# Post-norm attention and expert layer on eight cores: x reloaded in float32 in every pass, last head's turned copies all on ScalarE, rescale factors in three operations

**Profile.** The page is one execution under the profiler, slowest core; times in us unless marked ns, Lnnn a source line. Parts: engine busy times, 40 slices in busy tenths (PEclk is TensorE's granted clock), DMA queues, the critical chain, the costliest instruction groups (busy, mean ns, idle before and its releaser), DMA issues.

```text
span 3177.5 us, 61560 instructions; the slowest of 8 cores (3167.4 to 3177.5 us)
## 1 busy us (share of the span) xinstructions
PE 2916.5 (92%) x20032; PEld 1554.8 (49%) x20032; DVE 2200.2 (69%) x4160; ACT 2105.7 (66%) x3858; POOL 118.1 (4%) x172
## 2 busy tenths in 40 slices
PE   4569999999999999999999999999999977988895
PEld 1225555555555555555555555555555533443442
DVE  0048878787878787878787878787878788334434
ACT  0147777777777777777777777777777776444545
POOL 0000000000000000000000000000000000000000
PEclk8789999999999999999999999999999999999997
DMA  9963434343434343434343434343433361722211
GB/s 176 208 179 110 135 112 136 111 135 111 136 111 130 110 130 110 130 110 130 110 130 110 130 110 130 110 130 111 129 111 110 110 113 43 152 58 60 60 47 67
DMA packets 94863, 368.92 MB, mean 116 GB/s; under 512 B 4576, under 2 KB 20960, under 8 KB 88672
## 3 DMA queue, kind: packets, MB, share of 16 engines
q0 software_dynamic: 70272, 314.62, 33.5%
q1 hardware_dynamic: 24288, 50.37, 4.7%
HBM read 385.98 MB, written 41.94 MB: 135 GB/s over the span
## 4 chain that ended last, share of the span: by engine, by line
PE 81%; DMA 6%; DVE 5%; ACT 4%; issue 4%; ACTq 0%; DVEq 0%; POOL 0%; POOLq 0%; SPq 0%
PE psP L329 30%; PE psQ L355 14%; PE psS L341 13%; PE psO L368 13%; PE psD L386 7%; DMA big<-xch 3%; DVE negm L617 3%; DMA xbf<-big 2%; PE psE L458 2%; PE psH L445 1%; PE psP L324 1%; ACT big L510 1%; ACT big L501 1%; DVE big L715 1%; DVE big L641 1%
## 5 line engine op out<-in xcount | busy, mean ns | idle before, releaser
L617 DVE TENSOR_REDUCE negm<-psS 128x1 f32<-128x1024 f32 x1024 | 1251.8, 1222 | 548.1 <-PE psS L341 547.2
L329 PE MATMUL psP<-big 128*128 128x512 bf16 x5120 | 1290.5, 383 | 109.0 <-DMA big<-xch 87.6
L510 ACT ACTIVATE big<-psS,negm 128x1024 bf16<-128x1024 f32 x768 | 857.2, 1116 | 482.6 <-DVE negm L617 481.3
L329 PEld LDWEIGHTS psP<-big 128*128 128x128 bf16 x5120 | 501.3, 99 | 711.3 <-issue 134.8
L341 PE MATMUL psS<-big 128*128 128x512 bf16 x2048 | 610.2, 380 | 0.7 <-ACT big L510 0.6
L368 PE MATMUL psO<-big 128*128 128x512 bf16 x2048 | 599.3, 379 | 0.0
L355 PEld LDWEIGHTS psQ<-identb,big 128*128 128x128 bf16 x6144 | 395.9, 98 | 257.3 <-issue 117.1
L355 PE MATMUL psQ<-identb,big 128*128 128x128 bf16 x6144 | 468.2, 219 | 44.5 <-ACT big L501 35.4
L501 ACT COPY big<-psQ 128x512 f32<-128x512 f32 x768 | 443.1, 577 | 12.3 <-PE psQ L355 12.1
L510 ACT ACTIVATE pb<-psS,negm 128x1024 bf16<-128x1024 f32 x256 | 285.3, 1115 | 183.1 <-DVE negm L617 182.7
L641 DVE TENSOR_SCALAR big<-big,gch 128x1024 bf16<-128x1024 bf16 x768 | 340.4, 486 | 0.0
(11 more groups left out here) (80 smaller groups left out, 1355.2 us busy)
## 6 DMA issues: line engine op xcount, KB each, us to landing
big<-xbf POOLq DMA_DIRECT2D x120, 2048.0 KB, 8.4
big<-wh POOLq DMA_DIRECT2D x15, 1536.0 KB, 17.0
big<-xch POOLq DMA_DIRECT2D x8, 2048.0 KB, 21.3
xbf<-big SPq DMA_DIRECT2D x8, 2048.0 KB, 21.4
adram<-ost SPq DMA_DIRECT2D x64, 128.0 KB, 3.6
big<-woch POOLq DMA_DIRECT2D x4, 2048.0 KB, 39.6
big<-adram SPq DMA_DIRECT2D x4, 2048.0 KB, 13.6
y<-big SPq DMA_DIRECT2D x8, 1024.0 KB, 4.3
```

The costliest lines, as they stand in the source:

```text
L329: mm = eng.matmul(bank, WB[hp % 2][:, m * 2048 + k * 128:m * 2048 + (k + 1) * 128], XB[t % 2][:, k * 512:(k + 1) * 512], start=(k == 0), s ...
L510: eng.activation(PB[R % 4][:, c * 1024:(c + 1) * 1024], psS[:, (s % 2) * 1024:(s % 2 + 1) * 1024], AF.Exp, bias=negm[:, b + c:b + c + 1], ...
L617: eng.reduce_max(negm[:, b + c:b + c + 1], psS[:, (s % 2) * 1024:(s % 2 + 1) * 1024], axis=AX.X, negate=True).then_inc(sM, 1)
```

**Starting point.**

- time, median of 3 (lowest, highest): 3182.91 us (3181.81, 3183.3)
- time of the profiled execution: 3179.07 us
- its span on the slowest core: 3177.5 us
- PE busy: 2916.5 us (92%)
- VectorE (DVE) busy: 2200.2 us (69%)
- ScalarE (ACT) busy: 2105.7 us (66%)
- DMA read from HBM, written: 385.98 MB, 41.94 MB
- pass 0, chain from 44 to 195 us: four stores to xbf 71 us, three loads of xch 67 us, the first reload from xbf 10 us
- chain that ended last: PE 81%, DMA 6%, DVE 5%, ACT 4%, issue 4%

**Task.**

```python
# x: (4, 4096, 2048) float32, 16 heads of 128
xq, xk, xv = x @ wq.T, x @ wk.T, x @ wv.T          # split into heads
probs = softmax(einsum('bqhd,bkhd->bhqk', xq, xk))
a = einsum('bhqk,bkhd->bqhd', probs, xv) @ wo.T
x = layernorm(x + a)
# experts: E = 8, rank 64, every token takes its best one
logits = x @ Wr.T + br
idx, w = argmax(softmax(logits)), max(softmax(logits))
y = (B[idx] @ (A[idx] @ x)) / 64 * w
x = layernorm(x + y)
```

**Change tried.** Three things. The store of x as bf16 and the reload from it are gone: passes 1 to 15 load x from its float32 source, as pass 0 does, and pass 0's loads wait for no store. `on_dve` gives VectorE every fourth copy of turned probabilities except in the last 64 steps, where ScalarE has them all; the counts that TensorE waits for follow. In `gains` one operation makes the products and their sum, where there were two.

```diff
--- before.py
+++ after.py
@@ -39,7 +39,6 @@
 
     y = nc.dram_tensor("y", [NQ, D], F32, kind="ExternalOutput")
 
-    xbf = nc.dram_tensor("xbf", [8, 4, 128, 2048], BF16)
     adram = nc.dram_tensor("adram", [H, 128, NQ], BF16)
 
     from contextlib import ExitStack
@@ -107,7 +106,7 @@
 
     sLd, sLdG = sem("ld"), sem("ldg")
     sW0, sW = sem("w0"), [sem("wa"), sem("wb")]
-    sX, sXS = [sem("x0"), sem("x1")], [sem("xs0"), sem("xs1")]
+    sX = [sem("x0"), sem("x1")]
     sPJ, sPE = sem("proj"), sem("projev")
     sS, sM, sE = sem("score"), sem("max"), sem("exp")
     sN, sF, sG, sDV, sRS = sem("negmax"), sem("factor"), sem("gain"), sem("den"), sem("scaled")
@@ -194,11 +193,12 @@
 
     AV_FIRST = [0, 0, 3] + [6 + 2 * i for i in range(14)]
 
+    def on_dve(i):
+        return i % 4 == 0 and i < NSTEP - 64
+
     def evac_count(i):
-        return (3 * (i // 4) + i % 4, i // 4 + 1)
-
-    def x_scratch(t):
-        return dap(xbf, t * 128 * 8192, [[2048, 128], [128 * 2048, 4], [1, 2048]])
+        dves = sum(on_dve(k) for k in range(i + 1))
+        return (i + 1 - dves, dves)
 
     def x_count(hp, t):
         return 16 * (4 * hp + t // 2 + 1)
@@ -216,18 +216,15 @@
             eng.dma_start(XB[1][:, :], xch.ap()[1, :, :]).then_inc(sX[1], 16)
             for t in range(2, 8):
                 eng.wait_ge(sPJ, job_no[("V", 0, t - 2)] + 1)
-                eng.wait_ge(sXS[t % 2], 16 * (t // 2))
                 eng.dma_start(XB[t % 2][:, :], xch.ap()[t, :, :]).then_inc(sX[t % 2], 16)
             eng.dma_start(WB[1][:, :], wh.ap()[1, :, :]).then_inc(sW[1], 16)
             eng.dma_start(wrtb[:, :], WrTd.ap()[:, :]).then_inc(sLdG, 16)
-            for p in range(2):
-                eng.wait_ge(sXS[p], 64)
             for hp in range(1, H):
                 for t in range(8):
                     if hp + 1 < H and t == 2:
                         weights(hp + 1)
                     eng.wait_ge(sPJ, job_no[("V", hp, t - 2) if t >= 2 else ("V", hp - 1, t + 6)] + 1)
-                    eng.dma_start(XB[t % 2].rearrange("p (n f) -> p n f", n=4), x_scratch(t)).then_inc(sX[t % 2], 16)
+                    eng.dma_start(XB[t % 2][:, :], xch.ap()[t, :, :]).then_inc(sX[t % 2], 16)
 
 
             def residual(i):
@@ -264,10 +261,6 @@
                 if i:
                     eng.wait_ge(sLd, 16 * i)
                 eng.dma_start(dst[:, :], src.ap()[:, :]).then_inc(sLd, 16)
-
-            for t in range(8):
-                eng.wait_ge(sX[t % 2], x_count(0, t))
-                eng.dma_start(x_scratch(t), XB[t % 2].rearrange("p (n f) -> p n f", n=4)).then_inc(sXS[t % 2], 16)
 
             def store(G):
                 eng.wait_ge(sO, G + 1)
@@ -358,8 +351,9 @@
 
             def values(G, first, last):
                 if first == 0:
-                    eng.wait_ge(sTA, 12 * (G + 1))
-                    eng.wait_ge(sTD, 4 * (G + 1))
+                    acts, dves = evac_count(16 * G + 15)
+                    eng.wait_ge(sTA, acts)
+                    eng.wait_ge(sTD, dves)
                     if G % 4 == 0:
                         eng.wait_ge(sPE, job_no[("T", G // 4, 7)] + 1)
                     if G >= 1:
@@ -432,8 +426,8 @@
                 eng.wait_ge(sTXS, flip_no[("x", i, 1)] + 1)
                 if i == 0:
                     eng.wait_ge(sO, NG)
-                    eng.wait_ge(sTA, 3 * NSTEP // 4)
-                    eng.wait_ge(sTD, NSTEP // 4)
+                    eng.wait_ge(sTA, evac_count(NSTEP - 1)[0])
+                    eng.wait_ge(sTD, evac_count(NSTEP - 1)[1])
                     eng.wait_ge(sAT, 16)
                     eng.wait_ge(sLdG, 16)
                 else:
@@ -572,7 +566,7 @@
                     evacuate(p)
             for s in range(NSTEP + VLAG + 1):
                 i = s - 1 - TLAG
-                if 0 <= i < NSTEP and i % 4 != 0:
+                if 0 <= i < NSTEP and not on_dve(i):
                     place(i)
                 if s >= VLAG + 16 and (s - VLAG) % 16 == 0:
                     output((s - VLAG) // 16 - 1)
@@ -625,12 +619,11 @@
                 b = (R % 3) * 4
                 eng.wait_ge(sF, R + 1)
                 eng.wait_ge(sE, 4 * R + 4)
-                eng.tensor_mul(den[:, 0:4], fch[:, b:b + 4], lsum[:, b:b + 4]).then_inc(sDV, 1)
-                eng.wait_ge(sDV, 3 * R + 1)
-                eng.reduce_sum(den[:, 4:5], den[:, 0:4], axis=AX.X).then_inc(sDV, 1)
-                eng.wait_ge(sDV, 3 * R + 2)
+                eng.scalar_tensor_tensor(den[:, 0:4], fch[:, b:b + 4], 1.0, lsum[:, b:b + 4], ALU.mult, ALU.mult,
+                                         accum_out=den[:, 4:5]).then_inc(sDV, 1)
+                eng.wait_ge(sDV, 2 * R + 1)
                 eng.reciprocal(den[:, 5:6], den[:, 4:5]).then_inc(sDV, 1)
-                eng.wait_ge(sDV, 3 * R + 3)
+                eng.wait_ge(sDV, 2 * R + 2)
                 eng.tensor_scalar(gch[:, b:b + 4], fch[:, b:b + 4], den[:, 5:6], None, ALU.mult).then_inc(sG, 1)
 
             def rescale(R, c):
@@ -726,7 +719,7 @@
 
             for s in range(NSTEP + VLAG + 1):
                 i = s - 1 - TLAG
-                if 0 <= i < NSTEP and i % 4 == 0:
+                if 0 <= i < NSTEP and on_dve(i):
                     place(i)
                 if s < NSTEP:
                     maximum(s)
```

**Estimate beforehand.** The prediction took TensorE to bound heads 1 to 15, so each of its stalls adds to the end. Its terms, +70 - 42 - 6 = +22 us, gave 3205 us, range 3150 to 3275.

**Outcome.** Run time went down by 1.4%.

The changed kernel takes 3135.82 us (median; 3133.61 to 3141.94) against 3182.8 us, a ratio of 0.9856 with a 95% interval of 0.9839 to 0.9873: 47 us faster, where 22 us slower was forecast, and below the forecast range of 3150 to 3275 us. The profiled execution took 3141.94 us, span 3140.4 us on core 0.

What follows compares the result with a forecast made beforehand.

Steps and rivals of the forecast that it cites:

- Pass 0, forecast -42 us: Pass 0: without 71 us of stores, loads overlap and the second head's first x tile ends near 153 us, not 195.
- Six loads: Pass 0: loads from 44 us at about 15 us each, then the second head's weights and first x tile.
- The heads, forecast +70 us: Short x tiles miss a 17 us landing by about 2 us; two TensorE stalls of some 2.3 us per head, 15 heads.
- the strongest way to the other side: Steady state: loads issued alone land in about 15.5 us, almost no stalls, near 3145 us; faster was given 0.30.
- Head 15 and the factors, forecast -6 us: Last head: VectorE leads and loses sixteen 0.69 us copies, ScalarE gains sixteen of 0.58 us; with shorter factor chain about -6 us.

**Why the prediction was wrong.**

The main cause of the 47 us is the stores of the bf16 copy of x in pass 0. Reloading float32 without stores, and nothing else of the change, measured 3137.7 us against 3182.8 before and 3135.8 for the whole change. With the stores put back and the reload left in float32 it took 3188.5 us; with stores of a sixteenth of the size 3145.0 us. So of the 52.6 us that go with the stores, 43.5 us are their traffic, through DMA engines that were already busy all the time, and 9.2 us the waiting of loads for stores. The steps add up to the whole: the copies and factors alone -3.5 us, float32 instead of bf16 reload with the stores kept +9.2 us, the stores gone -52.6 us, together -47 us.

**Pass 0, forecast -42 us: the size right, the path only in part.** The second head's first tile was to land near 153 us instead of 195, as the stores go; its first matmul came at 153.06 us against 195.56 us on the slowest cores. The forecast let the DMA queue run through from 44 us at about 15 us a load. Six loads, the weights (three quarters of a load) and the tile make 116 us at that price, which ends at 160 us, not at 153. The first of the six was issued at 37.6 us, so the number came out with some luck. And the queue doesn't run through: a load still waits for the values job two tiles back, and of the 110 us of chain before the second head nearly 49 us are not loads but almost all matmuls.

**The heads, forecast +70 us: the step that failed.** The rule was that a load must land within the gap to the next issue, 15.2 us in the shortest tile, that the float32 load takes 16.8 us or more, and that TensorE stalls for some 2.3 us twice in each head. The rule stands; the landing time was mis-sized. The tiles landed in a median of 14.9 us on the slowest core and 13.7 to 14.9 us on the others, and the four loads of one head that fall on short gaps in 14.5, 15.2, 14.6 and 15.1 us against gaps of 15.2, 15.7, 16.5 and 15.25 us. TensorE waited 1.3 us for x in 300 to 2480 us, and thirteen heads take 2048 to 2050 us on every core, against 2049 us before. With a quarter more to read, which made the landing 18.3 us, it waited 116.7 us over the heads, 32 times or 2.3 times in a head, and the kernel took 3307 us. The changed kernel has nothing to spare in its tightest gap: over fourteen heads that load landed in 14.6 to 15.8 us.

**Where 16.8 came from.** It was read from two loads of the same size at the end of the kernel, `BTd` (16.8 us) and `ATd` (18.6 us), which have residual loads issued right behind them. After the change these same loads still take 16.9 and 17.7 us. In the heads, too, the load with the weights right behind it takes longer: 16.1 to 17.3 us in thirteen heads, and 14.4 us in the last pass, where no weights follow. So the prediction took a crowded queue's time for a load that goes alone; that this is also why `BTd` and `ATd` are slow fits, but wasn't tried on them. It named landings near 15.5 us, and 3145 us for them, as the strongest way to the other side, and gave a faster kernel 0.30.

An estimate could be made without these loads. Each core's share of HBM when both cores of a pair stream is about 358 GB/s by the Trainium skill, HBM Reference, section Specifications (TRN2), and a DMA issued from GpSimd has a fixed part of some 2.0 us by the Trainium skill, DMA: Bandwidth & Descriptors, section Anatomy of one DMA — SWDGE (gpsimd) path. For 4.19 MB that makes an estimate of 11.7 + 2.0 = 13.7 us. The traces are near it and not on it: the median is 13.7 to 14.9 us by core, 14.9 us on the slowest, and the fastest load took 12.3 us (13.6 us on the slowest core).

**Head 15 and the factors, forecast -6 us: right way, too large.** The x path of before with the rest of the change measured 3179.3 us, 3.5 us less. The last head is 2.6 us shorter in the trace. ScalarE, given 16 more copies of 0.58 us, went from 90.4 to 99.0 us of 130 while VectorE went from 109.0 to 101.2, so they now run level.

**What is left.** With the stores kept, float32 against bf16 reload costs 9 us, of which 5 us are seen at the start of the second head's pass, where nothing hides the load, and nothing in the heads behind it. Where the other 4 us lie is open.

**What to carry over.**

A prefetch is free up to its deadline and costs the whole excess beyond it, so compare the landing time under the load that the queue will really have with the shortest gap between issues, not with the mean one: here 14.9 us against 15.25 us cost almost nothing (1.3 us of waits), and 18.3 us cost 171 us. Take the landing time from a transfer with the same neighbours in the queue. And a smaller copy made to save later traffic has to be paid for where it is made: this one halved reads that TensorE hid anyway, and was written in the stage that waits for DMA.

**What the runs showed beyond this.**

In the profiled execution of the changed kernel the start of the second head's pass ran at different clocks on different cores. Windows of core 1, then core 2, same stretch:

```profile
160.00:240.00 80.00, 79.01 (x474) 40.92 (x473) 59.59 (x110) 55.96 (x106) 1.58 (x3) 0.81 0.49 94
```

```profile
160.00:240.00 80.00, 73.74 (x510) 38.51 (x510) 65.68 (x122) 60.28 (x115) 2.14 (x4) 1.00 0.54 104
```

On core 1, and on core 0 alike, TensorE was granted 0.81 of full clock. This isn't a mean of its levels of 1.2 and 2.4 GHz: core 0 shows 0.81 in each of the four stretches of 20 us from 160 to 240 us, and 1.00 from 260 us on. 474 instead of 510 matmuls get done. Through pass 0, before this stretch, TensorE kept waiting for DMA on all cores alike. From the end of its first tile in this pass to the same point one head later core 0 takes 161.0 us and core 1 162.2 us, the other six 154.8 to 154.9 us, so the lower clock costs 6 to 7 us. Core 0 is the slowest core of that execution, whose 3141.94 us is the longest of the four; in the other three all cores averaged 0.979 or more. Why the full clock came later on these two cores was not settled.
